# A two-pass dynamic depthwise convolution: the last batch in one form throughout, and another order of pooling and loading

## The chip, the cores and the metric

The kernel runs on one core of one Trainium2 chip. The metric is the device time of one execution in microseconds (us), from the first to the last instruction and what the runtime puts around them. A version is judged by the median of its runs.

## What is computed

For each of 4 images the network makes its own depthwise filter: 9 taps per channel, of which a mask keeps four (the three of the row above, and the left neighbour in the own row).

```python
# x: (4, 192, 256, 256) float32; h = 48 hidden units
pooled = x.mean(axis=(2, 3))
t = pooled @ w1.T
t = gamma * (t - running_mean) * rsqrt(running_var + 1e-5) + beta
t = relu(t)
wt = (t @ w2.T + b2).reshape(b * 192, 1, 3, 3) * mask
out = depthwise_conv(x.reshape(1, b * 192, 256, 256), wt, padding=1) + bias
```

An image has to be read whole before its filter is known, and is needed again for the convolution.

## The kernel before

A batch is one image. It is cut into `TPB` = 48 tiles of 128 partitions x 2048 float32 (1 MB): 64 channels times two half-images on the partitions, 8 image rows along the free axis; 16 tiles make a channel group, and a batch has three groups. SBUF holds `S` = 24 tile slots. Of a batch, the first `KEEP` = 21 tiles stay in their slots from pooling to convolution; the other `OTHERS` = 27 are loaded for pooling ("pass") and loaded a second time for the convolution ("again"). `LEAD` = 3 slots and, in the first batch, a ring of `PASS` = 6 take the passing tiles. So 75 MB are loaded and 48 MB stored per batch.

While batch b is convolved, batch b+1 is loaded and pooled. `steps()` writes out by hand which load stands at which turn (tile of the convolution) of SyncE's queue (SP), `pools()` at which turn ScalarE (ACT) pools it, and `place()` and `ring()` which slot a tile takes. SP issues the loads in that order, each after the semaphore that says that its slot is free (`freed(m)`: VectorE has finished tile m and TensorE the edge of the next one; or `pooled`: the tile before it in the slot has been pooled). ACT issues the stores.

Pooling a tile is one ACT activation with an accumulator (L398). Of each next batch, however, VectorE pools the three lead tiles with a reduction (`pool_lead`, L630): two before it starts the batch's first tile, the third within that tile (L645, L655). When all are pooled, a change of batch runs: VectorE adds up the sums (L622), TensorE runs the first small layer (`net`, L515), ACT its relu (L413), TensorE the second layer (`net_taps`, L504) in three parts, ACT copies the taps from PSUM (`set_taps`, L419), GpSimd (POOL) spreads them to diagonal matrices (L370). Part 0, for the first channel group, is made at the change; parts 1 and 2 come after the first tile's matmuls (L588), and ACT copies them at the second turn (L479). The results of both layers stand in the upper halves of the two PSUM tiles (L191, L192); the lower halves `conv_ps` take the convolution's matmuls.

A tile is convolved in one of two forms.

- The normal form: ACT writes own-row tap plus bias to an output buffer (`start`, L430 and L431), VectorE adds the three upper taps to the lower half of the rows (L634, three instructions), TensorE makes the three upper taps of the upper half of the rows with diagonal matrices, and VectorE adds them in (L658).
- The GpSimd form, for tiles from `FIRST_L` = 148 on, so for all but the first four tiles of the last batch: ACT seeds the lower half of PSUM with one tap (`start_last`, L441) and writes tap plus bias to a scratch buffer z (L448, L449), VectorE adds one tap to PSUM (L634) and one row of z (L666), TensorE makes only two taps of the upper half (L568), VectorE takes PSUM and the last tap to the output buffer (L673, L637), and POOL adds z (L382). It uses six slots for z and for three more output buffers.

VectorE, ACT, POOL and TensorE each run through the tiles in order and wait for one another by semaphores (`started`, `ps_full`, `done`, `z_made`, `z_added`).

At the start, SP loads three passing tiles, then 14 small arrays of weights and the first halo row, then the other passing tiles as their slots are pooled, then the 21 kept ones (16 of them two to a DMA, `pair_of`), then the three lead tiles of batch 1.

## Time and profile before

| what | us |
|---|---|
| median of 3 runs (1269.38 to 1272.62) | 1269.81 |
| the profiled execution | 1272.58 |
| its span, first to last instruction | 1270.9 |
| TensorE busy (matmul) | 1002.0 |
| VectorE busy | 934.1 |
| ACT busy | 821.9 |
| POOL busy | 193.4 |
| DMA, mean rate over the span | 407 GB/s, 517.61 MB |

Busy times are sums over the whole span, and the stages differ: which engine or transfer ends last has to be read stage by stage, from the table of slices, from stretches cut at the changes of batch (near 125, 439, 746 and 1045 us), and from the chain of work that ended last.

### The profile page before, as it was taken

To read this page: it belongs to the slowest core of one execution; us is meant where nothing else is said; L and a number is where in the kernel's file an instruction comes from. 1 tells how busy PE (TensorE), PEld (TensorE's weight loads), DVE (VectorE), ACT (ScalarE), POOL (GpSimd) and SP (SyncE) were. 2 spreads that over 40 slices of the span, in tenths; PEclk is the share of its full clock that TensorE was granted. 3 is DMA by queue.
4 is the path that set the end of the run, shared out by engine and by line. 5 is a ranking of instruction groups with operands and counts; after the bars stand their busy time and mean duration, and the time that the engine had idled before them with its cause. 6 is when DMAs were issued, how large, how long until landed. Compare 5 with 4: busy or idle time off the path is not lost.

```text
span 1270.9 us, 8078 instructions
## 1 busy us (share of the span) xinstructions
PE 1002.0 (79%) x2562; PEld 456.3 (36%) x2562; DVE 934.1 (74%) x795; ACT 821.9 (65%) x817; POOL 193.4 (15%) x86
## 2 busy tenths in 40 slices
PE   0003998896789899889599899988948989988885
PEld 0003543442333544334243354344423435333331
DVE  0000887795777888888487888888848787999997
ACT  6878598632676659843366658883256674777774
POOL 0000000000000000000000000000000000899998
PEclk9999999999899899999799989999979998999998
DMA  8999899999999999999999999999999995699996
GB/s 355 422 423 425 351 425 427 427 426 426 427 426 427 407 385 428 426 426 427 426 426 426 428 373 426 426 427 427 426 426 426 426 417 235 275 424 426 423 426 286
DMA packets 71630, 517.61 MB, mean 407 GB/s; under 512 B 8642, under 2 KB 9538, under 8 KB 9636
## 3 DMA queue, kind: packets, MB, share of 16 engines
q1 hardware_dynamic: 43940, 315.76, 59.8%
q10 hardware_dynamic: 27648, 201.34, 37.6%
q8 instruction: 21, 0.34, 0.1%
q14 instruction: 21, 0.17, 0.0%
HBM read 315.74 MB, written 201.33 MB: 407 GB/s over the span
## 4 chain that ended last, share of the span: by engine, by line
DMA 59%; DVE 21%; ACT 10%; issue 5%; PE 3%; SPq 1%; POOLq 0%; DVEq 0%; ACTq 0%
DMA slots<-x_dram 31%; DMA out_dram<-outs 28%; DVE outs L634 7%; ACT outs L431 6%; DVE tile_ps L634 4%; ACT slots L398 3%; PE tile_ps L497 3%; DVE outs L637 3%; DVE slots L637 2%; DVE outs L658 2%; DVE tile_ps L666 2%; DVE sums L630 1%; ACT outs L430 1%; POOLq L163 0%; DVE outs L673 0%
## 5 line engine op out<-in xcount | busy, mean ns | idle before, releaser
L497 PE MATMUL tile_ps<-slots,mats 128*128 128x510 f32 (+3 forms) x2154 | 943.0, 592 | 124.3 <-DVE outs L658 104.6
L634 DVE SCALAR_TENSOR_TENSOR outs<-slots,taps,outs 128x1020 f32<-128x1020 f32 (+1 forms) x444 | 569.1, 1282 | 185.7 <-ACT outs L431 174.9
L497 PEld LDWEIGHTS tile_ps<-slots,mats 128*128 128x128 f32 x2154 | 406.6, 193 | 651.6 <-issue 644.9
L398 ACT ACTIVATE slots<-slots 128x2048 f32<-128x2048 f32 x183 | 347.7, 1900 | 104.0 <-DMA slots<-x_dram 104.0
L431 ACT ACTIVATE outs<-slots,bias_sb,taps 128x2040 f32<-128x2040 f32 x148 | 306.7, 2072 | 0.0
L430 ACT ACTIVATE outs<-bias_sb 128x8 f32<-128x8 f32 x148 | 31.4, 212 | 272.0 <-DMA out_dram<-outs 220.7
L658 DVE TENSOR_TENSOR outs<-outs,tile_ps 128x1024 f32<-128x1024 f32 x148 | 179.7, 1214 | 4.2 <-PE tile_ps L497 4.0
L370 POOL TENSOR_SCALAR_AFFINE_SELECT mats<-taps 128x128 f32<-128x128 f32 x34 | 16.6, 510 | 1047.8 <-PE tile_ps L497 543.3
L497 PE MATMUL tile_ps<-w_sb 128*48 128x144 f32 x164 | 26.9, 321 | 121.0 <-ACT slots L398 116.4
L382 POOL TENSOR_TENSOR outs<-outs,slots 128x1792 f32<-128x1792 f32 x23 | 92.1, 4005 | 21.3 <-DVE outs L637 20.8
L449 ACT ACTIVATE slots<-slots,bias_sb,taps 128x2040 f32<-128x2040 f32 x44 | 91.4, 2076 | 0.0
L382 POOL TENSOR_TENSOR slots<-slots 128x1792 f32<-128x1792 f32 x21 | 84.2, 4007 | 3.3 <-DVE slots L637 2.9
L622 DVE TENSOR_REDUCE group_sums<-sums 128x3 f32<-128x48 f32 x4 | 0.8, 198 | 108.8 <-ACT slots L398 108.8
L441 ACT ACTIVATE tile_ps<-slots,taps 128x1024 f32<-128x1024 f32 x44 | 49.2, 1118 | 44.9 <-DVE outs L637 20.2
L497 PEld LDWEIGHTS tile_ps<-w_sb 128*48 128x48 f32 x164 | 21.3, 138 | 125.1 <-issue 116.2
L634 DVE SCALAR_TENSOR_TENSOR tile_ps<-slots,taps,tile_ps 128x1020 f32<-128x1020 f32 x44 | 56.3, 1279 | 0.0
L637 DVE SCALAR_TENSOR_TENSOR outs<-slots,taps,tile_ps 128x2040 f32<-128x2040 f32 (+2 forms) x25 | 53.6, 2150 | 0.0
L637 DVE SCALAR_TENSOR_TENSOR slots<-slots,taps,tile_ps 128x2040 f32<-128x2040 f32 (+1 forms) x21 | 48.7, 2318 | 0.0
L398 ACT ACTIVATION_READ_ACCUMULATOR slots<-slots 128x1 f32 x183 | 34.1, 186 | 0.0
L497 PE MATMUL tile_ps<-halo,mats 128*128 128x255 f32 (+1 forms) x68 | 21.9, 467 | 6.6 <-DVE outs L658 5.2
L630 DVE TENSOR_REDUCE sums<-slots 128x1 f32<-128x2048 f32 x9 | 20.5, 2282 | 8.0 <-DMA slots<-x_dram 8.0
L666 DVE TENSOR_TENSOR tile_ps<-tile_ps,slots 128x256 f32<-128x256 f32 x44 | 19.0, 433 | 1.5
(35 smaller groups left out, 75.2 us busy)
## 6 DMA issues: line engine op xcount, KB each, us to landing
slots<-x_dram SPq DMA_DIRECT2D x284, 1024.0 KB, 18.7
out_dram<-outs ACTq DMA_DIRECT2D x171, 1024.0 KB, 9.1
out_dram<-slots ACTq DMA_DIRECT2D x21, 1024.0 KB, 9.9
slots<-x_dram SPq DMA_DIRECT2D x8, 2048.0 KB, 27.4
halo<-x_dram SPq DMA_DIRECT2D x12, 64.0 KB, 16.1
w_sb<-w_dram SPq DMA_DIRECT2D x2, 144.0 KB
w_sb<-w_dram SPq DMA_DIRECT2D x1, 72.0 KB
w_sb<-b_dram SPq DMA_DIRECT2D x2, 3.0 KB
```

The source lines that it names most:

```text
L382: gp.tensor_tensor(ob[:, 0:GR * W], ob[:, 0:GR * W], zb[:, 0:GR * W], ALU.add).then_inc(z_added, 1)
L398: act.activation(x_t, x_t, ACT.Copy, accum_out=to).then_inc(pooled, 1)
L430: act.activation(rows(o, 0, ROWS, 0, 1), bias_sb[:, g:g + 1].to_broadcast([P, ROWS]), ACT.Copy)
L431: act.activation(rows(o, 0, ROWS, 1, W), rows(xt(n), 0, ROWS, 0, W - 1), ACT.Identity, scale=tap(n, 3), bias=bias_sb[:, g:g + 1]).then_inc ...
L441: act.activation(tile_ps[n % 2][:, AF:], x_n[:, AF - W:FREE - W], ACT.Copy, scale=tap(n, 1))\
L449: act.activation(rows(z, 0, ROWS, 1, W), rows(x_n, 0, ROWS, 0, W - 1), ACT.Identity, scale=tap(n, 3), bias=bias_sb[:, g:g + 1]).then_inc(z ...
L497: return nc.tensor.matmul(out_ap, lhsT, rhs, start=start, stop=stop)
L630: V.tensor_reduce(sums[:, i // TPG, i % TPG:i % TPG + 1], slot(s), mybir.AxisListType.X, ALU.add)\
L634: return V.scalar_tensor_tensor(o, xr, tap(n, k), o, ALU.mult, ALU.add)
L637: return V.scalar_tensor_tensor(o, xr, tap(n, 2), ps, ALU.mult, ALU.add)
L658: V.tensor_tensor(ob[:, 0:AF], ob[:, 0:AF], ps[:, :], ALU.add).then_inc(done, 1)
L666: V.tensor_tensor(ps[:, GR * W:], ps[:, GR * W:], z_buf(n)[:, GR * W:], ALU.add).then_inc(low_added, 1)
```

## The change

- The last batch is in the GpSimd form from its first tile on (`FIRST_L` = 144). For this the results of the small layers move to the lower PSUM halves, and TensorE waits for the copied taps ahead of a batch's first two tiles. All 27 second loads of that batch now come from turn 147 on; before, three came at turns 141 to 143 and 24 from turn 150 on.
- VectorE pools two lead tiles ahead of the first batch's first tile, and one at the two later changes; ACT pools the others at the first turn of the batch, and copies tap parts 1 and 2 behind them.
- At the start, 15 kept tiles (seven pairs and one) are loaded right behind the first three passing tiles; weights and halo stand behind nine tile entries of the list (ten tiles) instead of three; kept tiles 0 to 2 and 18 to 20 come last, one to a DMA.
- Slots are numbered one further on (`place` gives (i + 1) mod 24).

```diff
+EARLY = 15
-LAST = 4
-ZS = 3
-DEAD = ZS + XO
-FIRST_L = NT - TPB + LAST
-LIVE = S - DEAD
+FIRST_L = NT - TPB
+ZS = LEAD
+LIVE = S - ZS - XO
...
+def place(b, i):
+    if b == B - 1 and i >= KEEP:
+        return 1 + XO + (i - KEEP) % LIVE
+    return (i + 1) % S
 def late_turn(j):
-    return NT - TPB + DEAD + (j - LEAD) * 7 // 5
+    return FIRST_L + XO + j * 7 // 5
...
-    before += [("pass", 0, m) for m in range(OTHERS)] + [("keep", 0, r) for r in range(KEEP)]
+    before += [("pass", 0, m) for m in range(LEAD)] + [("keep", 0, LEAD + r) for r in range(EARLY)]
+    before += [("pass", 0, m) for m in range(LEAD, OTHERS)]
+    before += [("keep", 0, r) for r in range(KEEP) if not LEAD <= r < LEAD + EARLY]
     before += [("pass", 1, m) for m in range(LEAD)]
...
+def by_dve(load):
+    kind, b, m = load
+    return kind == "pass" and b and m < (2 if b == 1 else 1)
 def pools():
     at = [[] for _ in range(NT + LAG)]
+    at[0] += [x for x in BEFORE[TPB:] if not by_dve(x)]
...
-            if kind == "pass" and m >= LEAD:
+            if kind == "pass" and not by_dve(x):
                 at[n + LAG if n % TPB < BUSY else n // TPB * TPB + TPB].append(x)
...
-        hid_ps = tile_ps[0][:, AF:AF + BANK]
-        taps_ps = [tile_ps[0][:, AF + BANK:], tile_ps[1][:, AF:AF + BANK], tile_ps[1][:, AF + BANK:]]
+        hid_ps = conv_ps[0][:, 0:BANK]
+        taps_ps = [conv_ps[0][:, BANK:], conv_ps[1][:, 0:BANK], conv_ps[1][:, BANK:]]
...
-                if k == LEAD - 1:
+                if k == 3 * LEAD - 1:
                     sp.dma_start(w1_sb[:, :, :], w1).then_inc(const_in, 16)
...
-            for what in first[:LEAD]:
+            for what in first[:LEAD + EARLY]:
                 pool(what)
             act.wait_ge(bn_set, 1)
             act.activation(ROOT, VAR_EPS, ACT.Sqrt).then_inc(bn_set, 1)
...
+                begin = start_last if n + 1 >= FIRST_L else start
                 if not last_of_batch:
-                    start(n + 1)
-                if i == 1:
+                    begin(n + 1)
+                for what in POOLS[n]:
+                    pool(what)
+                if i == 0:
                     set_taps(b, 1)
                     set_taps(b, 2)
-                for what in POOLS[n]:
-                    pool(what)
...
                 if n >= 2:
                     pe.wait_ge(done, n - 1)
+                if i < 2:
+                    pe.wait_ge(taps_set, TAPS_SET * b + (TAPS_SET if i else 1))
...
                 if i == 0:
+                    if b:
+                        pe.wait_ge(done, n)
                     net_taps(b, 1)
                     net_taps(b, 2)
...
-                leads = n % TPB == 0 and n // TPB < B - 1
-                if leads:
-                    for m in range(LEAD - 1):
-                        pool_lead(n // TPB + 1, m)
+                if n % TPB == 0:
+                    for _, b, m in LEADS:
+                        if b == n // TPB + 1:
+                            pool_lead(b, m)
...
-                if leads:
-                    pool_lead(n // TPB + 1, LEAD - 1)
                 dve.wait_ge(ps_full, n + 1)
```

Three places show what the tables make of this. First ACT at the change to the second batch, from its small layer (`h_sb`) to the store of that batch's first tile; before:

```order
L413 ACTIVATE h_sb<-tile_ps,bn 48x1 x2
L407 DMA out_dram<-outs 128x2048
L419 ACTIVATE taps<-tile_ps 128x4
L430 ACTIVATE outs<-bias_sb 128x8
L431 ACTIVATE outs<-slots,bias_sb,taps 128x8x255
L430 ACTIVATE outs<-bias_sb 128x8
L431 ACTIVATE outs<-slots,bias_sb,taps 128x8x255
L407 DMA out_dram<-outs 128x2048
L430 ACTIVATE outs<-bias_sb 128x8
L431 ACTIVATE outs<-slots,bias_sb,taps 128x8x255
L419 ACTIVATE taps<-tile_ps 128x2
L419 ACTIVATE taps<-tile_ps 128x6
```

and with the change:

```order
L427 ACTIVATE h_sb<-tile_ps,bn 48x1 x2
L421 DMA out_dram<-outs 128x2048
L433 ACTIVATE taps<-tile_ps 128x4
L444 ACTIVATE outs<-bias_sb 128x8
L445 ACTIVATE outs<-slots,bias_sb,taps 128x8x255
L444 ACTIVATE outs<-bias_sb 128x8
L445 ACTIVATE outs<-slots,bias_sb,taps 128x8x255
L412 ACTIVATE slots,sums<-slots 128x2048 x2
L433 ACTIVATE taps<-tile_ps 128x2
L433 ACTIVATE taps<-tile_ps 128x6
L421 DMA out_dram<-outs 128x2048
```

Two pools and the two copies of taps now stand ahead of the first tile's store, instead of the copies behind the start of the third tile.

The second place is VectorE there, from the end of the batch to the second tile; before:

```order
L658 TENSOR_TENSOR outs<-outs,tile_ps 128x1024
L630 TENSOR_REDUCE sums<-slots 128x1 x2
L634 SCALAR_TENSOR_TENSOR outs<-slots,taps,outs 128x1024
L634 SCALAR_TENSOR_TENSOR outs<-slots,taps,outs 128x4x255 x2
L630 TENSOR_REDUCE sums<-slots 128x1
L658 TENSOR_TENSOR outs<-outs,tile_ps 128x1024
```

and with the change:

```order
L676 TENSOR_TENSOR outs<-outs,tile_ps 128x1024
L650 TENSOR_REDUCE sums<-slots 128x1
L654 SCALAR_TENSOR_TENSOR outs<-slots,taps,outs 128x1024
L654 SCALAR_TENSOR_TENSOR outs<-slots,taps,outs 128x4x255 x2
L676 TENSOR_TENSOR outs<-outs,tile_ps 128x1024
```

Two of three reductions are gone, one of them from between the tile's taps and its sum.

The third is ACT at the change to the last batch, with the change (before, the rows are those of the first fence):

```order
L427 ACTIVATE h_sb<-tile_ps,bn 48x1 x2
L421 DMA out_dram<-outs 128x2048
L433 ACTIVATE taps<-tile_ps 128x4
L457 ACTIVATE tile_ps<-slots,taps 128x1024
L465 ACTIVATE slots<-bias_sb 128x8
L466 ACTIVATE slots<-slots,bias_sb,taps 128x8x255
L457 ACTIVATE tile_ps<-slots,taps 128x1024
L465 ACTIVATE slots<-bias_sb 128x8
L466 ACTIVATE slots<-slots,bias_sb,taps 128x8x255
L433 ACTIVATE taps<-tile_ps 128x2
L433 ACTIVATE taps<-tile_ps 128x6
```

The first two tiles are started in the GpSimd form, and the copies of tap parts 1 and 2 stand directly behind them.

## Rows read from the trace of the kernel before

**Rows 1.** The page's span in 40 slices: transfer rate.

```profile
GB/s 355 422 423 425 351 425 427 427 426 426 427 426 427 407 385 428 426 426 427 426 426 426 428 373 426 426 427 427 426 426 426 426 417 235 275 424 426 423 426 286
```

**Rows 2.** Stretches: length, busy us of PE, PEld, DVE, ACT, POOL; clock, DMA share, GB/s.

```profile
125.00:155.00 30.00, 29.58 (x141) 17.89 (x140) 24.56 (x19) 16.16 (x21) 2.18 (x5) 1.00 0.88 346
155.00:439.00 284.00, 244.45 (x602) 110.30 (x601) 222.59 (x180) 181.93 (x181) 2.92 (x7) 0.95 1.01 424
439.00:480.00 41.00, 41.00 (x110) 19.99 (x109) 36.34 (x28) 23.57 (x26) 1.38 (x2) 0.96 0.97 395
...
746.00:790.00 44.00, 43.98 (x116) 21.04 (x114) 38.97 (x30) 25.78 (x29) 1.38 (x2) 0.96 0.98 397
...
1050.00:1060.00 10.00, 10.00 (x35) 6.85 (x35) 4.15 (x4) 4.55 (x5) 0.78 (x3) 0.67 0.74 301
...
1100.00:1240.00 140.00, 123.12 (x286) 51.42 (x285) 135.77 (x140) 108.70 (x102) 134.82 (x36) 1.00 1.01 425
```

**Rows 3.** The chain that ended last, last batch: start, us, what.

```profile
1084.60 1.45 DVE outs L637
...
1255.93 1.46 DVE outs L637
```

**Rows 4.** The start: a stretch as in rows 2, 9 to 16 us.

```profile
9.00:16.00 7.00, 0.00 (x0) 0.00 (x0) 0.69 (x5) 5.35 (x7) 0.00 (x0) 1.00 0.75 259
```

**Rows 5.** Timeline (start, us, what): SP's fourth tile load, ACT's pool of it.

```profile
9.11 25.75 SPq L316 DMA_DIRECT2D slots<-x_dram  x13
...
17.60 1.91 ACT L398 ACTIVATE slots<-slots 128x2048 f32<-128x2048 f32 x1 [2.27 <-DMA slots<-x_dram]
```

**Rows 6.** DMA issues, 131.2 to 131.5 us: one tile load alone, us to landing.

```profile
slots<-x_dram SPq DMA_DIRECT2D x1, 1024.0 KB, 5.9
```

**Rows 7.** Timeline of ACT: pools of kept tiles 18 (with 19 in one DMA) and 20.

```profile
123.85 1.91 ACT L398 ACTIVATE slots<-slots 128x2048 f32<-128x2048 f32 x1 [1.00 <-DMA slots<-x_dram]
...
127.65 1.90 ACT L398 ACTIVATE slots<-slots 128x2048 f32<-128x2048 f32 x1
```

**Rows 8.** Timeline at the change to batch 1: VectorE, ACT, TensorE.

```profile
442.16 3.91 DVE L634 SCALAR_TENSOR_TENSOR outs<-slots,taps,outs 128x1024 f32<-128x1024 f32 x3
445.99 2.28 DVE L630 TENSOR_REDUCE sums<-slots 128x1 f32<-128x2048 f32 x1
448.18 1.21 DVE L658 TENSOR_TENSOR outs<-outs,tile_ps 128x1024 f32<-128x1024 f32 x1
...
439.44 2.07 ACT L431 ACTIVATE outs<-slots,bias_sb,taps 128x2040 f32<-128x2040 f32 x1
449.43 0.34 ACTq L407 DMA_DIRECT2D out_dram<-outs  x1
...
445.32 1.51 PE L497 MATMUL tile_ps<-h_sb,w_sb 49*128 49x1 f32 x16
```

**Rows 9.** DMA issues, 435 to 436 us: the third lead load of batch 2.

```profile
slots<-x_dram SPq DMA_DIRECT2D x1, 1024.0 KB, 9.1
```

**Rows 10.** Timeline from the change to the last batch: ACT, TensorE, VectorE.

```profile
1051.00 0.17 ACT L419 ACTIVATE taps<-tile_ps 128x4 f32<-128x4 f32 x1 [1.30 <-PE tile_ps L497]
...
1073.30 1.12 ACT L441 ACTIVATE tile_ps<-slots,taps 128x1024 f32<-128x1024 f32 x1 [2.95 <-DVE outs L658]
...
1074.45 2.07 ACT L449 ACTIVATE slots<-slots,bias_sb,taps 128x2040 f32<-128x2040 f32 x1
...
1052.02 2.92 PE L497 MATMUL tile_ps<-halo,mats 128*128 128x256 f32 x6
1054.73 4.92 PE L497 MATMUL tile_ps<-slots,mats 128*128 128x256 f32 x12
1059.59 1.51 PE L497 MATMUL tile_ps<-h_sb,w_sb 49*128 49x1 f32 x16
1061.03 29.63 PE L497 MATMUL tile_ps<-slots,mats 128*128 128x512 f32 x68
...
1080.35 2.33 DVE L637 SCALAR_TENSOR_TENSOR outs<-slots,taps,tile_ps 128x2040 f32<-128x2040 f32 x1
```

More of the change, by code:

```diff
@@ L101, in steps @@
             for k in range(LEAD):
-                at[b * TPB + BUSY + k].append(nxt[k])
-        else:
-            for j in range(LEAD, OTHERS):
-                at[late_turn(j)].append(("again", b, j))
+                at[b * TPB + BUSY + k].append(("pass", b + 2, k))
+    for j in range(OTHERS):
+        at[late_turn(j)].append(("again", B - 1, j))
     return before, at
@@ L111 @@
 LATE = 3
-LATEST = 2
 def slot_of(load):
     kind, b, m = load
-    return ring(m) if kind == "pass" else m if kind == "keep" else place(b, KEEP + m)
+    return ring(m) if kind == "pass" else place(b, m if kind == "keep" else KEEP + m)
 def pair_of(load):
     kind, b, m = load
-    return ("keep", 0, m - m % 2) if kind == "keep" and b == 0 and LEAD < m < KEEP - 1 else load
+    return ("keep", 0, m - m % 2) if kind == "keep" and b == 0 and LEAD < m < LEAD + EARLY else load
 def counts():
@@ L275, in freed, with pooled_by_all, wait_place @@
                     sp.wait_ge(edge_done, m + 2)
-            def load(what):
+            def pooled_by_all(what):
+                if what in LEADS:
+                    sp.wait_ge(lead_pooled, LEADS[what] + 1)
+                else:
+                    sp.wait_ge(pooled, ORDER[what] + 1)
+            def wait_place(what):
                 kind, b, m = what
-                s, _ = LANDS[what]
                 if kind == "pass":
@@ L300, in load @@
                     elif m < LEAD:
-                        sp.wait_ge(pooled, order(0, "pass", OTHERS - LEAD + m) + 1)
-                    i = m
-                else:
-                    i = KEEP + m
-                    if m < PASS and b < B - 1:
-                        sp.wait_ge(pooled, order(b + 1, "pass", OTHERS - PASS + m) + 1)
-                    elif b == B - 1 and i >= S:
+                        pooled_by_all(("pass", 0, OTHERS - LEAD + m))
+                else:
+                    if b == B - 1:
                         freed(late_turn(m))
-                    else:
-                        freed(b * TPB + i - S)
-                if pair_of(("keep", b, m + 1)) == what:
-                    src = x_g[b * GPB + i // TPG][:, i % TPG * FREE:(i % TPG + 2) * FREE]
-                    sp.dma_start(slots[:, s * FREE:(s + 2) * FREE], src).then_inc(landed[s], 16)
-                else:
-                    sp.dma_start(slot(s), x_dram(b, i)).then_inc(landed[s], 16)
+                    elif m < PASS:
+                        pooled_by_all(("pass", b + 1, OTHERS - PASS + m))
+                    else:
+                        freed(b * TPB + KEEP + m - S)
+            def load(what):
+                kind, b, m = what
+                s, _ = LANDS[what]
+                i = m if kind == "keep" else KEEP + m
+                both = pair_of((kind, b, m + 1)) == what
+                wait_place(what)
+                if both:
+                    wait_place((kind, b, m + 1))
+                size = 2 * FREE if both else FREE
+                sp.dma_start(slots[:, s * FREE:s * FREE + size],
+                             x_g[b * GPB + i // TPG][:, i % TPG * FREE:i % TPG * FREE + size]).then_inc(landed[s], 16)
             def load_halo(g):
@@ L372, in matrices @@
                                      channel_multiplier=1).then_inc(mats_built, 1)
-            for gg in range(B * GPB - 2):
+            for gg in range(FIRST_L // TPG):
                 matrices(gg, 3)
-            matrices(B * GPB - 2, 2)
+            matrices(FIRST_L // TPG, 2)
             for n in range(FIRST_L, NT):
@@ L457, in _ @@
             act.activation(ROOT, VAR_EPS, ACT.Sqrt).then_inc(bn_set, 1)
-            for what in first[LEAD:]:
+            for what in first[LEAD + EARLY:]:
                 pool(what)
@@ L487, in _ @@
                     set_taps(b + 1, 0)
-                    start(n + 1)
+                    begin(n + 1)
                 else:
@@ L617, in sum_groups @@
             def sum_groups(b):
-                dve.wait_ge(pooled, order(b, "keep", KEEP - 1 - LATEST) + 1)
+                dve.wait_ge(pooled, ORDER["keep", b, KEEP - 1 - LATEST] + 1)
                 if b:
-                    dve.wait_ge(lead_pooled, LEAD * b)
+                    dve.wait_ge(lead_pooled, 1 + max(k for x, k in LEADS.items() if x[1] == b))
                 V.tensor_reduce(group_sums[:, :], sums[:, :, :], mybir.AxisListType.X, ALU.add).then_inc(summed, 1)
```

89 lines of the change are left out of this document (39 added, 50 removed).

## The prediction, made before the changed kernel was run

> **What bounds it now.** I read the slices first [rows 1]: the transfer rate stands at 423 to 428 GB/s in most of them and dips in the first, the fifth, around the 15th and the 24th, in the 33rd to 35th and in the last. Cut at the changes of batch [rows 2], the long stretch 155 to 439 us has a DMA share of 1.01 at 424 GB/s, while TensorE, VectorE and ACT have slack: the first three batches are bound by transfers, one tile of 1 MB takes 1.0486 / 0.426 = 2.46 us, and what counts there is time in which nothing is transferred. At 427 GB/s the two changes inside lose (1 - 395/427) x 41 = 3.1 us and (1 - 397/427) x 44 = 3.1 us, the first change (125 to 155 us) loses (1 - 346/427) x 30 = 5.7 us [rows 2], and the start, 9 to 16 us, (1 - 259/427) x 7 = 2.8 us [rows 4]. The last batch is different: transfers are full there too, but the chain runs over VectorE's last instruction of each tile, (1255.93 - 1084.60) / 41 = 4.18 us apart [rows 3], and VectorE is busy 135.8 of 140 us [rows 2]. There the end is the moment at which the batch begins plus VectorE's pace, so a tile that is slower than 4.18 us at its head delays the end.
>
> The sum goes against the profiled execution, 1272.58 us (its span 1270.9, 1.7 around it), which lies 2.8 above the median of 1269.81.
>
> **1. The start: -1.0.** Fifteen kept tiles need no pooled slot, so 18 tiles are queued without a wait. Before, the fourth load was issued at 9.11 and its pool began at 17.60 [rows 5]; alone, it would have landed 5.9 us after its issue [rows 6], at 15.0. So 2.6 us of its delay come from the weights and the halo ahead of it in the same queue, and these come again behind ten tiles; only the rest is the wait for a pooled slot. Bounds: 0 (the stretch of small transfers moves as it is) and -2.8 (all that is idle in 9 to 16 us is filled [rows 4]); I take -1.0, nearer to the first because of those 2.6 us. The Trainium skill (DMA: Bandwidth & Descriptors, Queues, rings and completion order) says that each DMA engine takes one ring's descriptors in ring order; by that alone the small transfers keep their whole price, this term would be 0 and the sum 11.7 instead of 12.7. The moved DMAs cost nothing else: VectorE's ten small instructions and ACT's square root wait some 25 us longer (ten tiles of 2.46); their result is used only when the last pools, from 123.85 us on [rows 7], are done.
>
> **2. The first change: -2.5.** Kept tile 20 waited for ACT, because 18 and 19 landed in one DMA: the three pools begin 3.8 us apart from first to last (123.85 to 127.65 [rows 7]); landing singly, 2.46 us behind the pair's time, tile 20 is pooled from 126.3 on, 1.3 us sooner. Then VectorE's third lead pool, 2.28 us like the one in rows 8, leaves the first tile: its sum and its store come some 3 us sooner, and the lead load behind that pool likewise, since ACT pools it right after starting the second tile. Against that, TensorE's second tile waits for the copies of the taps (0.7 sooner than before instead of 1.3), and the loads behind it hang on its edge. So one load and one store come 3 us sooner and the transfers behind them hardly: I take 2.5 of the 5.7 us. Bounds: 0 (all hangs on TensorE) and -5.7 (nothing idle).
>
> **3. The two changes inside: -2.0 and -1.9.** Before, VectorE waits for the second lead tile, begins the taps of the new batch's first tile at 442.16, pools the third lead tile from 445.99 on and adds TensorE's half from 448.18 on; the store leaves at 449.43 [rows 8]. Now VectorE pools one lead tile and begins the taps when ACT has started the tile, at 439.4 (the start of the second begins at 439.44 [rows 8]): they end at 443.3. The sum then waits for TensorE, which has finished the tile at 445.3 (its next work begins at 445.32 [rows 8]), and ends at 446.5. ACT starts the second tile until 441.5, pools the second lead tile, then waits for the third, landed at 435.4 + 9.1 = 444.5 [rows 9], until 446.5, then copies the taps when TensorE's 1.51 us for them are over (446.8 [rows 8]). The store leaves at 447.2, 2.2 sooner, and the load behind the third pool at 446.6, 1.7 sooner; the load behind the second pool comes 1.2 later, hidden behind the one in flight. New waits: TensorE's second tile behind the copies, 0.5 us later, and behind it the loads of the next slots. So of 3.1 us idle some 1.1 are left; at 746 to 790 us, where ACT must also wait for a store, 1.2. Bounds for each: 0 and -3.1.
>
> **4. The last batch: -5.3.** Taps are there at 1051.2 [rows 10]. Before, the four normal tiles and the fifth tile end 31.5 us later, at 1080.35 + 2.33 = 1082.7. Now: ACT seeds PSUM in 1.1 and makes z in 2.2 us, until 1054.5. TensorE has two of three taps, so two thirds of the 7.6 us from 1052.02 to 1059.6: until 1057.1. VectorE's end of the tile takes 2.4: 1059.5. TensorE's 1.51 us for the other taps and ACT's copy of them end at 1059.0, and the second tile has 8 matmuls at 29.63 / 68 = 0.44: until 1062.5; VectorE ends it at 1064.9. Three more tiles at 4.18 end at 1077.4 [rows 3, 10]. That is 5.3 us sooner, and from there the pace is VectorE's in both. Bounds: -3.9 (the first tile ends 1.2 behind TensorE's 1059.65, as before) and -6.5 (4.18 from the second tile on). The 27 second loads, now all inside this batch, cover each other: the three that went ahead of the change stood behind the last kept tile in SP's queue, so its landing gains nothing. POOL gets one more pair of matrices in its queue between tiles, about 1.4 us, and wins back 0.15 per tile (134.8 busy of 140 [rows 2]); nobody waits for it sooner than three tiles on.
>
> **Sum.** 1.0 + 2.5 + 2.0 + 1.9 + 5.3 = 12.7 us. Against the profiled execution 1259.9, against the median 1257.1, which is the forecast.
>
> **The rivals.**
> A. The gaps only move: the loads that count at a change hang on TensorE's edge, which now waits for the taps. Then terms 2 and 3 shrink to the 1.3 of the unpaired tile: 1.0 + 1.3 + 5.3 = 7.6, 1262.2. For it: 0.5 us later TensorE in every change; against it: the loads and stores that wait for VectorE are earlier by 2 us and are ready work.
> B. The gaps close almost wholly, and the small transfers run beside the large: 2.8 + 4.5 + 5.6 + 5.3 = 18.2, 1251.6. Against it: a lone load takes 5.9 us to land [rows 6], so a gap refills slowly.
> C. The last batch is bound by transfers: from turn 147 to 183 there are 27 loads and 36 stores, 63 x 2.46 = 155 us, against 36 x 4.18 = 150.5 for VectorE. If the buffers do not hold the 4.5 us, the gain is 8.2: 1261.6. Before, 24 loads in 32 turns ran the same ratio without VectorE waiting [rows 2, 3].
> D. Slower: TensorE stays at 1.2 GHz after the last change. In 1050 to 1060 us the granted clock was 0.67 with TensorE busy all the time [rows 2]; the first tiles now give it a third less work. At 1.2 GHz a tile is 8 x 0.87 = 7.0 us instead of VectorE's 4.18, 2.8 lost per tile: from the fifth such tile on the gain is gone, and eight of them make 1257.1 + 22.4 = 1279.5. Against it: with the same form the clock was 1.00 in 1100 to 1240 us at 123 busy of 140 [rows 2]. The Trainium skill (TensorE: Matmul & The Clock Gate, Part 1) has the throttled clock as the default state, which activity releases; by it the lighter first tiles are the risk, and the trace shows the release at the heavier ones alone.
>
> **How the numbers follow.** Forecast 0.56, A 0.20, B 0.11, C 0.08, D 0.05. A measurement can tell about 0.3%, 3.8 us. All of the forecast, A, B and C are faster by more; a weak form of A or C with half of term 4 could end within 3.8 us, for which I take 0.06 from them: faster 0.89, same 0.06, slower 0.05. The range takes in A and C above, with 2 us for the scatter of the medians, and B below: 1251.5 to 1264.0; left out are D and the weak forms.
>
> **What would show it.** Right: the stretch of the first change above 380 GB/s instead of 346, the two inner ones above 405 instead of 395 and 397; VectorE's sum of tile 48 directly behind TensorE, its store some 2 us sooner after the taps; the fifth tile of the last batch done some 26 us after the taps instead of 31.5; VectorE 4.18 us a tile to the end. Wrong: a granted clock below 1.00 past the second tile of the last batch, a wait of VectorE for a store there, or stretches at the changes that still lose 3 us each.

## The result and the profile after

The changed kernel takes 1267.82 us in the median (1264.89 to 1271.22, 20 runs), the kernel before in the same comparison 1270.82 (20 runs): ratio 0.9975, 95% interval 0.9964 to 0.9986. It is faster by 3.2 us (0.0025 x 1271), which is inside the 0.3% named in the prediction, and 1257.1 us was forecast, with a range of 1251.5 to 1264.0 and a chance of 0.06 for a time this close to the kernel before. The profiled execution took 1270.08 us, its span 1268.4; it lies at the upper end of the runs, so a second profile (run e11) stands beside it below.

Stretches of the changed kernel, columns as in [rows 2]; beside them the first 125 us of the kernel before.

```profile
0.00:125.00 125.00, 9.69 (x59) 8.55 (x60) 1.78 (x11) 93.33 (x95) 0.66 (x8) 1.00 0.97 402
9.00:16.00 7.00, 0.00 (x0) 0.00 (x0) 0.00 (x0) 5.86 (x7) 0.00 (x0) 1.00 1.02 435
...
24.00:40.00 16.00, 0.00 (x0) 0.00 (x0) 0.15 (x1) 8.93 (x11) 0.00 (x0) 1.00 0.83 332
27.00:30.00 3.00, 0.00 (x0) 0.00 (x0) 0.00 (x0) 1.99 (x3) 0.00 (x0) 1.00 0.51 135
125.00:155.00 30.00, 28.49 (x129) 17.50 (x128) 21.25 (x16) 19.05 (x23) 3.12 (x5) 0.94 0.97 376
439.00:480.00 41.00, 39.66 (x105) 19.12 (x105) 31.82 (x26) 26.46 (x29) 2.53 (x2) 0.95 1.00 394
448.00:452.00 4.00, 4.00 (x8) 1.59 (x8) 1.11 (x1) 0.73 (x1) 1.26 (x1) 0.73 0.97 377
746.00:790.00 44.00, 42.27 (x109) 20.25 (x109) 33.18 (x27) 28.57 (x30) 2.15 (x2) 0.91 0.99 382
756.00:760.00 4.00, 4.00 (x6) 1.43 (x6) 0.63 (x1) 0.63 (x1) 0.78 (x1) 0.50 0.92 385
1062.00:1066.00 4.00, 4.00 (x8) 1.62 (x7) 0.59 (x2) 1.45 (x1) 2.26 (x1) 0.68 0.00 0
1100.00:1240.00 140.00, 122.60 (x284) 50.97 (x283) 135.90 (x138) 107.77 (x101) 134.56 (x37) 1.00 1.01 426
```

```profile
0.00:125.00 125.00, 8.79 (x52) 7.96 (x53) 1.58 (x10) 93.02 (x94) 0.66 (x8) 1.00 0.98 406
```

The stretch 9 to 16 us is filled (435 GB/s, before 259 [rows 4]), but the hole has only moved: 24 to 40 us now has 332, and over the first 125 us fewer bytes have moved than before (402 against 406 GB/s, (1 - 402/406) x 125 = 1.2 us). The first change gained (376 against 346 [rows 2]). The two inner ones did not: 394 and 382 against 395 and 397. The second profile has 398, 378 and 397 in these three stretches, so one profile's figure is good to some 20 GB/s. TensorE's clock fell at the inner changes (0.73, 0.50), and once in the last batch (0.68).

The timeline of the changed kernel at the two inner changes: TensorE, ACT, VectorE, SP.

```profile
443.95 1.51 PE L511 MATMUL tile_ps<-h_sb,w_sb 49*128 49x1 f32 x16
446.81 9.61 PE L511 MATMUL tile_ps<-slots,mats 128*128 128x512 f32 x18 [1.34 <-ACT taps L433]
...
754.71 11.82 PE L511 MATMUL tile_ps<-slots,mats 128*128 128x512 f32 x20 [1.73 <-ACT taps L433]
...
441.92 1.89 ACT L412 ACTIVATE slots<-slots 128x2048 f32<-128x2048 f32 x1
...
444.53 1.91 ACT L412 ACTIVATE slots<-slots 128x2048 f32<-128x2048 f32 x1 [0.63 <-DMA slots<-x_dram]
445.51 0.34 ACTq L421 DMA_DIRECT2D out_dram<-outs  x1
...
446.44 0.22 ACT L433 ACTIVATE taps<-tile_ps 128x2 f32<-128x2 f32 x2
...
453.88 1.22 DVE L676 TENSOR_TENSOR outs<-outs,tile_ps 128x1024 f32<-128x1024 f32 x1 [4.77 <-PE tile_ps L511]
...
763.14 1.22 DVE L676 TENSOR_TENSOR outs<-outs,tile_ps 128x1024 f32<-128x1024 f32 x1 [6.51 <-PE tile_ps L511]
...
443.93 8.61 SPq L329 DMA_DIRECT2D slots<-x_dram  x3
```

Before, at the first of these two, TensorE's second tile and VectorE's sum of it:

```profile
446.76 9.69 PE L497 MATMUL tile_ps<-slots,mats 128*128 128x512 f32 x22
...
453.14 1.21 DVE L658 TENSOR_TENSOR outs<-outs,tile_ps 128x1024 f32<-128x1024 f32 x1
```

The chain that ended last in the changed kernel: start, us, what.

```profile
446.81 7.05 PE tile_ps L511 x12
...
754.71 8.40 PE tile_ps L511 x12
...
1059.91 5.38 PE tile_ps L511 x8
...
1069.74 1.45 DVE outs L657
...
1253.43 1.46 DVE slots L657
```

Read them together: the first tile's store leaves at 445.51, sooner than the 447.2 forecast. ACT copies the taps at 446.44, close to the 446.8 forecast. But TensorE had been done with its own part at 445.46 (443.95 + 1.51) and then stood idle for 1.34 us; after that its 12 matmuls took 7.05 us, with a granted clock of 0.73 in 448 to 452 us. VectorE waited 4.77 us for them, and 6.51 at the next change. What VectorE no longer pools, it now waits: the first tile's store leaves 3.9 us sooner than before (445.51 against 449.43 [rows 8]), but the second tile is added 0.7 us later (453.88 against 453.14). In the last batch VectorE runs at (1253.43 - 1069.74) / 44 = 4.17 us a tile.

### The profile page after: what moved, and what is told of

It is laid out like the page before. It is cut to its first block, busy times and chain, and to the rows that moved or that the text cites. A ratio compares the mean times of both kernels' runs of the same rounds, so it can differ in the third digit from the quotient of the medians.

```text
span 1268.4 us, 8103 instructions
## 1 busy us (share of the span) xinstructions
PE 997.7 (79%) x2562; PEld 455.9 (36%) x2562; DVE 919.8 (73%) x791; ACT 835.6 (66%) x831; POOL 211.3 (17%) x89
## 4 chain that ended last, share of the span: by engine, by line
DMA 59%; DVE 22%; ACT 10%; issue 4%; PE 3%; SPq 1%; POOLq 0%; DVEq 0%; ACTq 0%
DMA slots<-x_dram 35%; DMA out_dram<-outs 24%; DVE outs L654 7%; ACT outs L445 5%; DVE tile_ps L654 5%; ACT slots L412 3%; PE tile_ps L511 3%; DVE slots L657 3%; DVE outs L657 3%; DVE outs L676 2%; DVE tile_ps L684 2%; SPq L329 1%; ACT outs L444 1%; DVE slots L691 0%; POOLq L173 0%
## 5 line engine op out<-in xcount | busy, mean ns | idle before, releaser
L654 DVE SCALAR_TENSOR_TENSOR outs<-slots,taps,outs 128x1020 f32<-128x1020 f32 (+1 forms) x432 | 553.6, 1281 | 181.1 <-ACT outs L445 170.5
L412 ACT ACTIVATE slots<-slots 128x2048 f32<-128x2048 f32 x188 | 357.1, 1900 | 103.2 <-DMA slots<-x_dram 103.1
L445 ACT ACTIVATE outs<-slots,bias_sb,taps 128x2040 f32<-128x2040 f32 x144 | 298.5, 2073 | 0.3
L676 DVE TENSOR_TENSOR outs<-outs,tile_ps 128x1024 f32<-128x1024 f32 x144 | 174.8, 1214 | 16.1 <-PE tile_ps L511 15.4
L466 ACT ACTIVATE slots<-slots,bias_sb,taps 128x2040 f32<-128x2040 f32 x48 | 99.6, 2076 | 0.0
L396 POOL TENSOR_TENSOR slots<-slots 128x1792 f32<-128x1792 f32 x24 | 96.0, 4001 | 3.6 <-DVE slots L657 3.4
L457 ACT ACTIVATE tile_ps<-slots,taps 128x1024 f32<-128x1024 f32 x48 | 53.7, 1118 | 46.5 <-DVE outs L657 25.6
L654 DVE SCALAR_TENSOR_TENSOR tile_ps<-slots,taps,tile_ps 128x1020 f32<-128x1020 f32 x48 | 61.3, 1277 | 2.3 <-ACT tile_ps L457 2.3
L657 DVE SCALAR_TENSOR_TENSOR slots<-slots,taps,tile_ps 128x2040 f32<-128x2040 f32 (+2 forms) x26 | 55.9, 2155 | 0.0
L657 DVE SCALAR_TENSOR_TENSOR outs<-slots,taps,tile_ps 128x2040 f32<-128x2040 f32 (+1 forms) x24 | 55.4, 2306 | 0.0
```

What stands on the lines that cost most here:

```text
L396: gp.tensor_tensor(ob[:, 0:GR * W], ob[:, 0:GR * W], zb[:, 0:GR * W], ALU.add).then_inc(z_added, 1)
L412: act.activation(x_t, x_t, ACT.Copy, accum_out=to).then_inc(pooled, 1)
L445: act.activation(rows(o, 0, ROWS, 1, W), rows(xt(n), 0, ROWS, 0, W - 1), ACT.Identity, scale=tap(n, 3), bias=bias_sb[:, g:g + 1]).then_inc ...
L457: act.activation(tile_ps[n % 2][:, AF:], x_n[:, AF - W:FREE - W], ACT.Copy, scale=tap(n, 1))\
L466: act.activation(rows(z, 0, ROWS, 1, W), rows(x_n, 0, ROWS, 0, W - 1), ACT.Identity, scale=tap(n, 3), bias=bias_sb[:, g:g + 1]).then_inc(z ...
L654: return V.scalar_tensor_tensor(o, xr, tap(n, k), o, ALU.mult, ALU.add)
```

## The experiments

My theory: (a) the weights and the halo cost the same wherever they stand in SP's queue; (b) in the inner changes TensorE's new wait for the copies of the taps, and the clock that falls in it, eat what VectorE saves. Rivals: the clock alone; ACT's pools; the store behind the copies. Every ratio below is against the kernel before, run beside it, with a 95% interval; a difference of two ratios is uncertain by some 0.0018, 2.3 us.

| run | median us | ratio |
|---|---|---|
| e1 weights first | 1266.97 | 0.9957 (0.9944 to 0.9970) |
| e2 weights by ACT | 1264.71 | 0.9939 (0.9924 to 0.9953) |
| e3 keep warm | 1268.57 | 0.9971 (0.9959 to 0.9982) |
| e4 no tap wait | 1265.85 | 0.9945 (0.9932 to 0.9959) |
| e5 last batch alone | 1268.09 | 0.9972 (0.9962 to 0.9982) |
| e6 = e2 + e4 | 1262.32 | 0.9921 (0.9907 to 0.9935) |
| e7 = e6, leads on VectorE | 1266.32 | 0.9964 (0.9948 to 0.9979) |
| e8 = e6, warm small layer | 1263.06 | 0.9929 (0.9912 to 0.9947) |
| e9 = e4, early copies | 1263.96 | 0.9943 (0.9928 to 0.9957) |
| e10 = e4, old start | 1266.81 | 0.9964 (0.9951 to 0.9978) |
| e13 copies before pools | 1268.94 | 0.9979 (0.9968 to 0.9990) |
| e14 leads on VectorE | 1268.30 | 0.9972 (0.9958 to 0.9986) |
| e15 = e2 + e13 | 1266.45 | 0.9958 (0.9944 to 0.9971) |

### The start: e1, e2

```diff
-                if k == 3 * LEAD - 1:
+                if k == LEAD - 1:
```

> The changed kernel with the weights and the halo behind the first three tiles again (the 15 kept tiles stay early). Theory: the small transfers keep their whole price in the queue wherever they stand, 4.3 to 4.9 us in the landing of the tile behind them. Then the gap between two landings moves from 27.99-37.81 us back to about 11-17 us, the last kept tile lands within 1 us of 127.5, and the time is that of the changed kernel, 0 +- 1 us (3 us below the kernel before). Rival: in mid-queue they cost more, because pairs stand behind them: last kept tile 1 to 2 us sooner, and 4 to 5 us below the kernel before. Second rival, what the prediction took: their place was worth 1 us to the changed kernel, so it gets 1 us slower (2 us below the kernel before).

Measured: 0.9957, some 2.3 us below the changed kernel, which is just the uncertainty. The hole is back at 9 to 16 us (250 GB/s), 24 to 40 us has 430, the first 125 us have 405, and the last kept tile is pooled from 126.42 us on instead of 127.51. So the first rival fits best, and "the same wherever they stand" in theory (a) does not: in mid-queue the small transfers cost more, by the profile (405 - 402) / 406 x 125 = 0.9 us of transfers.

```diff
             act.wait_ge(cleared, 3)
+            act.dma_start(w1_sb[:, :, :], w1).then_inc(const_in, 16)
...
+            act.dma_start(halo[1:P:2, :], x_rows[0][0, P - 1]).then_inc(halo_in, 16)
             first = BEFORE[:TPB]
```

> The changed kernel with the weights and the first halo issued by ACT at the start instead of by SP in mid-queue. Theory: what costs is that they stand in the same queue as the tiles. Then the rate from 24 to 40 us rises from 332 to over 410 GB/s, no landing gap of 9.8 us is left, the last kept tile lands 3 to 4.9 us sooner than 127.48, and the time is 3 to 5 us below the changed kernel (6 to 8 below the kernel before). Rival: the small transfers take the DMA engines themselves, whichever queue issues them: the gap is elsewhere, the last kept tile within 1 us of 127.5, and the time within 1 us of the changed kernel.

Stretches of e2, the same columns:

```profile
0.00:125.00 125.00, 11.22 (x73) 9.79 (x74) 1.78 (x11) 95.22 (x97) 0.67 (x8) 1.00 1.00 409
9.00:16.00 7.00, 0.00 (x0) 0.00 (x0) 0.00 (x0) 6.57 (x8) 0.00 (x0) 1.00 1.03 381
...
24.00:40.00 16.00, 0.00 (x0) 0.00 (x0) 0.15 (x1) 12.25 (x14) 0.00 (x0) 1.00 1.01 427
```

The hole is gone (427 instead of 332). At 9 to 16 us, where the small transfers now run beside the tiles, they cost (1 - 381/435) x 7 = 0.9 us. The last kept tile is pooled from 125.14 us on, 2.4 sooner than in the changed kernel (3 to 4.9 were expected), and the ratio of 0.9939 is 4.6 us below it. SP's own time for issuing is not what was short: in the changed kernel it issued the tile behind the small transfers at 20.57, ahead of the hole. So what holds of theory (a) is that the shared queue costs, and the rival (the engines are taken whichever queue issues) falls but for those 0.9 us. The run also moves the small transfers to the start. Against e1, where they stand near the start but in SP's queue, it gains 2.3 us, again just the uncertainty, so queue and place are only partly separated.

### TensorE's wait and its clock: e3, e12, e8

```diff
                     net_taps(b, 2)
+                    if b < B - 1:
+                        keep_warm(tile_ps[0][:, AF:], 6)
```

> The changed kernel with six dummy matmuls of TensorE (into PSUM halves that nothing uses then) behind its taps of the first tile of batches 0 to 2, where it waits for ACT's copies of the taps. Theory: the idle wait makes the granted clock fall (0.73 in 448 to 452 us, 0.50 in 756 to 760), and this, not the wait, makes the second tile's 12 matmuls last 7.05 and 8.40 us. Then they take 5 to 6 us, VectorE's waits for them fall from 4.77 and 6.51 us to under 4, and the time falls by 1 to 3 us below the changed kernel. Rival: the clock falls for another reason (the wait of 1.3 to 1.7 us is too small a cause): second tiles still 7 to 8 us, time within 1 us of the changed kernel.

> The run e3 once more, for a second profile, as its first was the fastest of its runs. Theory, after e3: the dummies hold the clock behind the wait in most executions, and the time does not follow it, as the wait itself is what costs: second tiles at 5.4 us of matmuls, done 8 us or more behind the first. Rival: the dummies hold the clock only sometimes: here 0.5 to 0.75 again over the second tile, which takes 7 us or more, and so the median could not fall.

Stretches over the second tiles of the inner changes; of e3, then of e12:

```profile
446.00:454.00 8.00, 8.00 (x21) 3.53 (x20) 4.64 (x4) 1.36 (x1) 1.17 (x1) 1.00 0.98 353
754.00:764.00 10.00, 10.00 (x25) 4.49 (x24) 6.72 (x6) 3.50 (x3) 0.00 (x0) 1.00 1.00 423
```

```profile
446.00:454.00 8.00, 7.56 (x14) 3.35 (x15) 0.96 (x2) 2.37 (x6) 0.54 (x2) 0.79 0.91 336
754.00:764.00 10.00, 10.00 (x25) 4.52 (x25) 6.57 (x6) 4.43 (x4) 2.21 (x2) 1.00 0.99 380
```

In three of four places the dummies held the clock at 1.00. In the fourth TensorE waited another 2.20 us behind them, and the clock was 0.79, as the rival of e12 has it. The median did not follow: 0.9971, and the expectation of 1 to 3 us fell. But e3's profile is of the fastest of its 11 executions (1263.31 us). Over the whole span the clock of its executions was 0.966 in the median, hardly above the changed kernel's 0.964, and it was higher in the five shortest (0.966 to 0.973) than in the six longest (0.963 to 0.966). So dummies do not bring the median down; what the clock over the second tiles costs is not settled by e3.

In e8 five dummies fill TensorE's idle time in the first small layer.

```diff
                         if k == GPB:
+                            if b and not lo:
+                                keep_warm(taps_ps(b, 0), 5)
                             pe.wait_ge(pooled, ORDER["keep", b, KEEP - 1] + 1)
```

> The run e6 with five dummy matmuls of TensorE in the first small layer at each change, between the sums and the last two kept tiles, where TensorE is idle for 1.2 to 1.9 us before the granted clock falls to 0.50 in the first tile (436 to 442 us in the run e4). Theory: that idle time makes the clock fall; the clock over the first tile rises to 0.8 or more, the tile's 18 matmuls take under 6 us instead of 7 to 8, and the time falls by 1 to 3 us below e6. Rival: the clock falls because of the small matmuls that follow, not the idle time: 0.50 to 0.65 as before, time within 1 us of e6.

Stretches of e8 over the first tiles, and behind them TensorE's timeline there:

```profile
436.00:442.00 6.00, 6.00 (x29) 3.48 (x28) 5.89 (x6) 4.53 (x5) 0.00 (x0) 1.00 1.03 425
740.00:748.00 8.00, 7.91 (x39) 5.29 (x38) 6.75 (x6) 6.38 (x6) 0.75 (x3) 1.00 1.00 413
```

```profile
433.62 1.53 PE L516 MATMUL tile_ps<-halo,mats 128*128 128x256 f32 x6
434.99 4.02 PE L516 MATMUL tile_ps<-slots,mats 128*128 128x256 f32 x12
```

Here the clock stayed at 1.00 over both first tiles, the first of which took 1.53 + 4.02 = 5.5 us. That agrees with idle time as what lets it fall, but does not show it: without dummies, 436 to 442 us had 0.50 in e4, and 0.72 and 1.00 in the two profiles of the changed kernel. The time did not change: 0.9929 against 0.9921 of e6, although the clock over the whole span rose from 0.966 to 0.971 in the median of the executions.

### The wait itself: e4, e9, e13

e4 puts the results of the small layers of batches 0 to 2 back into the upper PSUM halves, without the waits that the lower ones need.

```diff
-                if i < 2:
+                if i < 2 and b == B - 1:
                     pe.wait_ge(taps_set, TAPS_SET * b + (TAPS_SET if i else 1))
...
+                if b < B - 1 and i == 1:
+                    set_taps(b, 1)
+                    set_taps(b, 2)
                 for what in POOLS[n]:
                     pool(what)
-                if i == 0:
+                if b == B - 1 and i == 0:
                     set_taps(b, 1)
...
                 if i == 0:
-                    if b:
+                    if b == B - 1:
                         pe.wait_ge(done, n)
```

The last of these waits, for VectorE's previous tile, held nothing up in the changed kernel: there the matmuls of the taps begin directly behind the first tile, at 443.95.

> The changed kernel with the results of the small layers of batches 0 to 2 in the upper PSUM halves, as before, so that TensorE waits for no copy of taps there, and ACT copies them at the second turn; the last batch keeps the lower halves and the wait. Theory: the new wait of TensorE and the clock that falls in it eat what VectorE's missing pools give. Then TensorE's second tile starts directly behind the first tile's taps (1.3 and 1.7 us sooner at 446.8 and 754.7) and takes 5 to 6 us, the second tile is done 2 to 4 us sooner after the taps, the stretches at the two inner changes rise from 394 and 382 to over 400 GB/s, and the time falls by 2 to 5 us below the changed kernel. Rival: ACT's two lead pools and what hangs on them set the change: second tile sooner, yet stretches and time within 1 us of the changed kernel.

e9 is e4 with the copies at the first turn as in the changed kernel: `if i == 0:` again.

> The run e4 (no wait of TensorE for the taps in batches 0 to 2), but with ACT's copies of the taps at the first turn, ahead of the first tile's store, as in the changed kernel. It separates the two edits of e4. Theory: TensorE's wait for the copies is the price: within 1 us of e4, 5.5 to 7 us below the kernel before. Rival: the copies standing ahead of the store on ACT are the price: near the changed kernel, 3 to 4 us below the kernel before, with the first tile's store at 445.5 to 447 us as there.

e13 keeps the wait and the lower halves, and swaps pools and copies on ACT.

```diff
-                for what in POOLS[n]:
-                    pool(what)
                 if i == 0:
                     set_taps(b, 1)
                     set_taps(b, 2)
+                for what in POOLS[n]:
+                    pool(what)
```

> The changed kernel (lower PSUM halves and wait as there) with ACT's two copies of the taps ahead of its lead pools at a batch's first turn instead of behind them. Theory: TensorE waits for the copies because ACT stands at the landing of the third lead tile first; with the copies in front the wait of 1.3 to 3.0 us shrinks to some 0.3 us, the second tile's matmuls take 5 to 6 us, and the time falls by 2 to 4 us below the changed kernel (5 to 7 below the kernel before). Rival: the lead pools, now later on ACT, hold back the next loads as much: within 1 us of the changed kernel.

Timeline of e9 at the first inner change: TensorE, ACT, SP.

```profile
442.75 13.54 PE L518 MATMUL tile_ps<-slots,mats 128*128 128x512 f32 x31
...
440.78 1.89 ACT L419 ACTIVATE slots<-slots 128x2048 f32<-128x2048 f32 x1
...
445.05 0.22 ACT L440 ACTIVATE taps<-tile_ps 128x2 f32<-128x2 f32 x2
...
442.79 9.19 SPq L336 DMA_DIRECT2D slots<-x_dram  x4
```

And of e13:

```profile
444.40 11.80 PE L511 MATMUL tile_ps<-slots,mats 128*128 128x512 f32 x27 [0.36 <-ACT taps L433]
...
443.17 0.17 ACT L433 ACTIVATE taps<-tile_ps 128x2 f32<-128x2 f32 x1 [1.28 <-PE tile_ps L511]
444.08 0.18 ACT L433 ACTIVATE taps<-tile_ps 128x6 f32<-128x6 f32 x1 [0.73 <-PE tile_ps L511]
444.15 1.90 ACT L412 ACTIVATE slots<-slots 128x2048 f32<-128x2048 f32 x1
...
446.17 7.44 SPq L329 DMA_DIRECT2D slots<-x_dram  x4
```

A stretch of e13 at the second inner change:

```profile
754.00:764.00 10.00, 10.00 (x24) 4.51 (x25) 7.74 (x7) 8.51 (x9) 2.00 (x2) 1.00 0.98 334
```

In e9 nothing holds TensorE up. e4 and e9 agree (0.9945, 0.9943), 3.8 to 4.1 us below the changed kernel, and the two inner stretches have 406 and 407 GB/s in e4, 418 and 410 in e9, instead of 394 and 382: the store behind the copies is not the price. But e13 gained nothing (0.9979), though TensorE waited only 0.36 us, and its second tiles took 5.39 us (in the chain) at a clock of 1.00. Its rows show why. ACT now stands idle for TensorE's taps, pools the second lead tile from 444.15 on instead of 441.92, and SP issues the load behind it at 446.17 instead of 443.93. By the profile the first inner change gained (409 instead of 394), the second did not (380; 754 to 764 us has 334, the changed kernel 335), and the first change of all lost (357 instead of 376). So my theory was too narrow. The change put three things in series, TensorE's first tile, ACT's copies with its two lead pools, TensorE's second tile; whichever goes first on ACT, the other is late, and loads hang on both. In e9 TensorE goes on at 442.75, before the copies (445.05), and the pool does not wait either.

### The parts by themselves: e5, e10, e7, e14

e5 is e4 with the start's order and VectorE's three lead pools of before, so the last batch's part alone; e10 is e4 with the old start only; e7 is e6, and e14 the changed kernel, with VectorE's pools of before.

```diff
-EARLY = 15
+EARLY = 0
...
-    return kind == "pass" and b and m < (2 if b == 1 else 1)
+    return kind == "pass" and b and m < LEAD
...
+                if n % TPB == 0 and n // TPB < B - 1:
+                    pool_lead(n // TPB + 1, LEAD - 1)
                 dve.wait_ge(ps_full, n + 1)
```

> The last batch's part of the change alone: GpSimd form from its first tile, with lower PSUM halves and the wait for the taps in that batch only; the start's order, VectorE's three lead pools and the upper halves in the first three batches are as before. Theory: the last batch's gain stands by itself; from its taps to the end of the span 214.4 to 215.4 us as in the changed kernel, where the kernel before has 219.9, and the time 4 to 5.5 us below the kernel before, so more than the whole change brought (3.0). Then the other parts of the change together cost 1 to 2.5 us. Rival: the last batch only looks shorter because its beginning came later; alone it gives less than 2 us.

> The run e4 with the start's order of the kernel before: weights behind the first three tiles, no kept tile early, kept tiles in pairs at the end; pooling at the changes stays as in the changed kernel. Theory: the weights in mid-queue cost 1 to 2.3 us in transfers and the early kept tiles give nothing: 1 to 2 us below e4, 7 to 9 below the kernel before; the last kept tile lands at 126.3 us instead of 126.7 to 127.5. Rival, term 1 and the unpaired tile of the prediction: the new order is worth 1 to 3 us, so this run is 1 to 3 us above e4.

> The run e6 with VectorE pooling all three lead tiles again at each change, as before (two ahead of the first tile, one within it). Theory: without the wait for the taps the freed VectorE is worth what was forecast, part of terms 2 and 3: 3 to 6 us slower than e6. Rival: TensorE's first tile, slowed by the clock in the small layers, sets the change in either case, and VectorE's pools lay in its shadow: within 1.5 us of e6.

> The changed kernel with VectorE pooling all three lead tiles as before (two ahead of the first tile, one within it); so ACT has no pool ahead of its copies of the taps, and TensorE's wait for them is short. Theory: pools on ACT and the wait that they put on TensorE cancel, so undoing the move costs nothing: within 1.5 us of the changed kernel, 2 to 4.5 us below the kernel before. Rival, terms 2 and 3 of the prediction: the move is worth some 5 us, so this run is 3 to 5 us above the changed kernel, level with the kernel before or slower.

e5: 0.9972, 3.6 us, just under the 4 to 5.5 expected: as much as the whole change, which brought 3.2. From its taps to the end of the span it takes 1263.8 - 1049.5 = 214.3 us. e14: 0.9972 against 0.9975: in the changed kernel no difference shows by who pools the lead tiles, although with VectorE's pools TensorE waits only 0.36 us at each change. e7 against e6: 0.0043, 5.4 us, as expected: without the wait it is worth that much. e10 fell the other way than I expected: 2.4 us above e4, so the new order of the start is worth something in the end (its interval just reaches zero), although in the first 125 us it is 1.2 us behind. By the profile 125 to 155 us has 368 GB/s in e10 and 382 in e4, but the two profiles of the changed kernel differ by more there (376 and 398), so where it comes back is not shown. The parts do not simply add, either: the new start and the weights' queue together bring 1.0 us with VectorE's pools (e5 to e7) and 5.5 with ACT's (e10 to e6).

### A second profile, and the best version: e11, e6, e15

> The changed kernel once more, for a second profile, as its first lies at the slow end of its runs. Theory: the losses seen in the first profile belong to the kernel: the landing gap of some 9.8 us behind the weights, TensorE's wait for the copies of the taps in the two inner changes, 1 us or more each, and second tiles that are done 8 us or more behind the first. Rival: the second tiles' 7 to 8.4 us of matmuls were one execution's clock: here 5 to 6 us, with a time of 1265 to 1268.

TensorE in e11 at both inner changes:

```profile
445.02 11.45 PE L511 MATMUL tile_ps<-slots,mats 128*128 128x512 f32 x20 [2.96 <-ACT taps L433]
...
754.69 11.49 PE L511 MATMUL tile_ps<-slots,mats 128*128 128x512 f32 x23 [1.68 <-ACT taps L433]
```

The waits are there again, 2.96 and 1.68 us, and the second tiles' matmuls take 8.03 and 6.80 us in the chain; it ran 1269.44 us. The losses belong to the kernel.

> The changed kernel with both edits that helped singly: weights and first halo issued by ACT, and the small layers of batches 0 to 2 in the upper PSUM halves, without the wait for the taps. Theory: two separate losses, so the gains add: 6 to 8.5 us below the changed kernel, 9 to 11.5 below the kernel before, about 1260 to 1262 us. Rival: both only shift the same transfers, one hides the other: no better than the better of the two, 6 to 8 us below the kernel before.

> The changed kernel with two small edits: weights and first halo issued by ACT at the start (as e2), and ACT's copies of the taps ahead of its lead pools (as e13). Theory: both losses go, as in e6, with the PSUM halves as the change has them: 1261.5 to 1263.5 us, within 1 us of e6 (9.5 below the kernel before). Rival: only e2's gain is left, 1264 to 1266 us.

e6 gives 1262.32 us, 10.0 below the kernel before (0.0079 x 1271) and 6.9 below the changed one: the gains of e2 and e4 (4.6 + 3.8 = 8.4) add within the uncertainty, and it is the fastest version that was run. e15 misses both ranges, on the rival's side: 1266.45 us, with 2.2 left over the changed kernel.

## Why the prediction was wrong

**The step that failed** is in terms 2 and 3: "New waits: TensorE's second tile behind the copies, 0.5 us later, and behind it the loads of the next slots". This was priced as 0.5 us of one engine, which the earlier stores and loads would more than make up. The start itself came as forecast. Measured from the copy of the first taps, TensorE's second tile began 446.81 - 436.45 = 10.4 us after it (10.5 in e11), and before 446.76 - 436.87 = 9.9. What was left out is that TensorE, whose first tile ran at a clock of 0.50 before (436 to 442 us) and at 0.72 and 1.00 in the two profiles of the changed kernel, was ready sooner, stood idle for 1.34 to 2.96 us, and then took 6.8 to 8.4 us for its second tile instead of the 5.39 it has at full clock. The larger mistake was to take the wait for the delay of one engine. ACT's pools, copies and TensorE had become one chain, which e13 shows from its other end. The wait for the taps costs 3.8 us (e4 to the changed kernel), where the forecast let it take only part of what the pools give.

From before to e5, e10, e4 and the changed kernel, each step adds one part. By the ratios:

| part | forecast | measured, +-2.3 |
|---|---|---|
| last batch (term 4) | -5.3 | -3.6 (e5) |
| lead pools on ACT, without the wait | | -1.0 (e5 to e10) |
| start and unpaired tile (1.0 + 1.3) | -2.3 | -2.4 (e10 to e4) |
| wait for the taps, batches 0 to 2 | | +3.8 (e4 to changed) |
| lead pools and wait together (rest of terms 2, 3) | -5.1 | +2.8 |

The second row lies within its uncertainty and the third at its edge. The order matters: with the weights on ACT's queue, the lead pools alone are worth 5.4 (e7 to e6). Of 12.7 us forecast, 7.9 are lost in the last row; term 4 lost 1.7, less than the uncertainty.

**1. The start.** If the size is right (-2.4 by the ratios, with 2.3 of uncertainty), that is luck, as the reason was not. I took the hole to be partly a wait for pooled slots; it moved whole behind the ten tiles, and at 125 us the transfers were 1.2 us behind. So the last kept tile, though it came unpaired, was pooled from 127.51 on, and not 1.3 us sooner than the 127.65 of [rows 7]. By the Trainium skill (DMA: Bandwidth & Descriptors, Queues, rings and completion order), which has each DMA engine take one ring's descriptors in ring order, the gain would be 0; the trace agrees for the first 125 us: the hole is in SP's queue and moves with it. The Trainium skill (DMA: Bandwidth & Descriptors, Issuing engines are not separate DMA queues) says that issuing from several engines saves only sequencer time. By that e2 would have gained next to nothing; it gained 4.6 us here, 2.3 of them against e1, so the measurement decides.

**2. The first change** gained in the profile (376 and, in e11, 398 instead of 346 GB/s; 380 wanted); TensorE's wait there was 0.36 us. With all three lead pools back on VectorE (e14) it has 344.

**3. The inner changes** gained nothing; above 405 was forecast, 394 and 382 came, 378 and 397 in e11. VectorE's part did what was forecast (the store at 445.51 and, at the next change, 753.02), to no use.

**4. The last batch.** Its form works as worked out, and the pace of 4.17 us holds to the end. Its one miss in this profile is again the second tile, as ACT, TensorE and VectorE show in the changed kernel:

```profile
1053.10 0.17 ACT L433 ACTIVATE taps<-tile_ps 128x4 f32<-128x4 f32 x1 [0.77 <-PE tile_ps L511]
...
1059.91 15.88 PE L511 MATMUL tile_ps<-slots,mats 128*128 128x512 f32 x32 [1.01 <-ACT taps L433]
...
1065.40 0.17 DVE L691 COPY outs<-tile_ps 128x8 f32<-128x8 f32 x1 [3.61 <-PE tile_ps L511]
...
1077.98 2.33 DVE L657 SCALAR_TENSOR_TENSOR slots<-slots,taps,tile_ps 128x2040 f32<-128x2040 f32 x1
```

In the two profiles, from the taps to the end of the span, 1270.9 - 1051.0 = 219.9 us became 1268.4 - 1053.1 = 215.3, 4.6 less. TensorE waited 1.01 us for the copies, its 8 matmuls took 5.38 us at a clock of 0.68 where 3.5 were forecast, and the fifth tile ended 1077.98 + 2.33 - 1053.27 = 27.0 us after the taps, not 26. Other executions differ: e11 has 27.5, with the clock low in the first tile (0.66 in 1050 to 1060 us), and e5 25.4, with 1.00 in both. The 3.6 of e5 and the 4.6 of the profiles differ by less than e5's uncertainty.

**The rivals.** A named the mechanism (loads hang on TensorE's edge, which waits for the taps), but it let terms 2 and 3 shrink and not turn into a loss, so its 1262.2 was also too low. B's closed gaps did not come, though the weights on another queue do run beside the tiles. C did not happen: no wait of VectorE for a store in the last batch. D did not either: 1.00 in 1100 to 1240 us.

What stays open: how the 3.8 us of the wait divide between TensorE's idle time, its clock and ACT's order. No run separates them: e8 held the clock over the first tiles only, e13 held it over the second ones but moved the pools, and in e3 it was held in the profiles and not shown to be in the median execution.

## What to carry to other kernels

When work is moved from a busy engine to an idle one, look at what stands behind it in the idle engine's queue and who waits for that; an engine with slack can still be in the middle of a chain. A wait that comes with a reused buffer (here a PSUM half) is priced by everything that is in series through it, in both orders, and the engine that waits must be timed at its clock in the new schedule and not in the old one. Small transfers are not hidden by moving them down the same queue; issue them from another.

## What the runs showed of the hardware

- Small transfers hold back the large ones behind them in the same queue, and much less those in another: with the weights in SP's queue the stretch behind them had 332 GB/s (24 to 40 us, changed kernel) or 250 (9 to 16 us, e1), with them in ACT's 427 and 381.
- In e4 TensorE was idle for 1.66 and 1.28 us in the first small layer, with 2.4 us of work between, and the granted clock fell to 0.50 behind it (438 to 442 us); in e8, with five dummies in the second of these gaps, it stayed at 1.00. Holding it over the first tiles changed no time that could be measured.
- One load per tile runs a little below two per DMA: 85 to 115 us had 428 GB/s before, with pairs, and 412 in the changed kernel, without (417 to 421 in e1, e2 and e4, which have the changed kernel's order). Where both load single tiles, 50 to 70 us, they had 422 and 419.
